# First attention: one accumulating routing job at head 8 in place of two jobs at head 10

## The chip, the cores and the metric

The kernel runs on one core of a Trainium2 chip. The metric is the device time of one execution in microseconds (us), from runs of the whole kernel; the median is taken. A core has five engines with their own instruction queues: TensorE (PE, matmuls; its weight loads are listed as PEld), VectorE (DVE), ScalarE (ACT), GpSimd (POOL) and SyncE (SP, which issues DMAs). They wait for one another through semaphores.

## The reference, cut to what matters

Two transformer layers follow each other, each with a cross attention and a mixture of experts. 16 batches of 100 tokens (256 wide) attend to 361 context rows over 16 heads. What the change touches is the routing between the first attention and the first experts: each token picks its two best of 8 experts.

```python
x = x + jnp.tanh(g_xattn[0]) * _L0_xattn_ref(_layernorm(x), ctx_1024, ctx_1024, ...)
x = x + jnp.tanh(g_ffn[0]) * _L0_ffn_ref(_layernorm(x), ...)
...
    lang_probs = jax.nn.softmax(x @ lang_w.T + lang_b, axis=-1)
    router_logits = x @ router_w.T + router_b + 0.1 * expert_weights
    router_probs = jax.nn.softmax(router_logits, axis=-1)
    top_p, top_i = jax.lax.top_k(router_probs, TOP_K)
    top_p = top_p / top_p.sum(axis=-1, keepdims=True)
    h = gelu(jnp.einsum('bsd,edh->bseh', x, w1) + b1)
    expert_out = jnp.einsum('bseh,ehd->bsed', h, w2) + b2
    return (top_p[..., None] * jnp.take_along_axis(expert_out, top_i[..., None], axis=2)).sum(axis=2)
```

The kernel computes only the experts that were picked. Each token's normalized row is scattered into its expert's rows of a buffer in DRAM, `moe_x`, with room for 1792 rows (CAP) per expert. The row's place is the expert's first row, plus the number of tokens of earlier batches that picked the expert, plus the number of earlier tokens of its own batch that did: its rank.

## The kernel before

The first attention (`attention0`) walks through 8 pairs of batches, in each pair 2 x 16 heads. A step is one head. Each engine has its own program, written out as a chain of steps; there is no scheduler, so the order in the queue is the order in the code, and what an engine is kept from doing it keeps waiting for.

PE does in each step, in this order: the scores of head h (`scores_of`, L845 and L846, which wait for the exponents of head h-2), the turning of the probabilities of head h-2 (L854), the side jobs of the step, and the product with the values of head h-3 (L866). DVE does: at h = 11 and h = 3 the scaling of the finished half of o (`scale_o`, L1038 and L1041), the negated maximum of the scores (L1022), the copy of the turned probabilities (L1029), the reads of the side jobs of the step before, and then pieces of routing and layer norm. ACT does the exponents (L958) and then the first reads of the side jobs of the same step.

Side jobs, listed by `side_jobs0(batch, h, odd)`, make what the heads need: K, Q and V (projections of keys, queries and values, L103 to L105 by `three_pass`), OT (turns o), OP (output projection, h = 9, 24 matmuls), XT (turns the normalized rows), logits (h = 2), and at h = 10, behind a K job, ranks and totals of the batch before the last (`older`). Each job gets the next of three PSUM banks (`RING = 3`), in the order of the list. `plan.before(j)` is the job three places earlier, and PE waits at the head of job j until that one has been read: by DVE if the kind is in the DVE list (K, Q, OT, OP, XT, logits, ranks, totals), else by ACT (V). For K and Q, ACT writes the rounded high part and DVE then the rest (L1056 for K, two instructions; L1065 for Q). So DVE's read of a job of step h stands in DVE's step h+1.

Routing of a batch goes over the steps two batches later. At h = 2 the logits, at h = 5 `choose` on DVE (ends with `both`, L628, one row of 8 per token, 1 where the expert was picked, and frees `hits`), then ranks: `earlier` (a triangle of ones) times `both` gives the count of earlier tokens, L831; totals: all ones times `both` gives the batch's count, L833. DVE adds the running totals `t.base` (`next_slot`) to the ranks (L1090) and the counts to `t.base` (L1092). `place` at DVE's step 11 (`RANKS_AT + 1`) turns ranks into slots (L642 to L646), `share_out` at step 12 makes the two gates (L634 to L637).

POOL's queue in a batch: at h = 6 the base row of the norm (L923), at h = 10 the inverse root of the first layer norm (L909 and L911, `y_rstd`, for which DVE's L1138 at its step 11 waits), at h = 11 three products (L930 to L934), at h = 12 (`SCATTER_AT`) the scatter of the batch before the last, two indirect DMAs (L652), at h = 13 the inverse root of the second norm. DVE's L1145 at h = 14 overwrites the normalized rows that a scatter reads, and waits until the previous scatter has landed.

After the last batch a tail of steps does what is left of the last two batches, 16 steps and then 14, without scores. Then the tile map (`TileMap.make`) takes `t.base` and works out which expert each tile of 256 rows belongs to, and the experts begin.

The odd counts of jobs: in the even batches of a pair the Q half jobs stand at h = 1 and 7; in the odd ones Q jobs stand at h = 3, 5, ... 15, behind the other job of the step. In the first two batches there is no `older`, so neither logits nor ranks nor totals.

Of the kernel before, what the change touches and what calls it, by code (L numbers as in the profile page):

```python
# [17 lines left out]
ALU = mybir.AluOpType  # L18
# [7 lines left out]
H = 16  # L26
DC = D // P
# [84 lines left out]
def allocate_persistent(nc, ctx, t):  # L112
# [19 lines left out]
    t.base = sb("next_slot", [S, E])  # L132
# [9 lines left out]
def prepare(nc, t, dram, inputs):  # L142
    with ExitStack() as ctx:
# [79 lines left out]
        def _(dve):  # L223
# [24 lines left out]
            for e in range(E):  # L248
                dve.memset(t.iota[:, e:e + 1], float(e))
                dve.memset(t.base[:, e:e + 1], float(e * CAP))  # L250
# [38 lines left out]
class Job:  # L289
# [3 lines left out]
    def __init__(self, part, kind, batch, args, step):  # L293
        self.part, self.kind, self.batch, self.args, self.step = part, kind, batch, args, step


def side_jobs0(batch, h, odd):
# [23 lines left out]
    if h == 10:  # L321
        jobs.append(("ranks", older, ()))
        jobs.append(("totals", older, ()))
# [24 lines left out]
PARTS = ("prologue", "first", "middle", "last", "tail")  # L348
PAIR_OF = {"prologue": 0, "first": 0, "last": PAIRS - 1, "tail": PAIRS}


class Plan:
# [3 lines left out]
    def __init__(self, side_jobs, prologue, act_kinds, dve_kinds, ring=RING, tail=1):  # L356
        self.ring, self.tail = ring, tail
        self.kinds = {"act": act_kinds, "dve": dve_kinds}
        self.jobs, count = [], {"all": 0, "act": 0, "dve": 0}
        for part in PARTS:  # L360
            if part == "last":
                for key in count:
                    count[key] += (PAIRS - 3) * self.per[key]
            before = dict(count)
            for where, (kind, batch, args) in self._listed(part, side_jobs, prologue):
                job = Job(part, kind, batch, args, where)
                job.n, job.n_act, job.n_dve = count["all"], count["act"], count["dve"]
                count["all"] += 1
                count["act"] += kind in act_kinds
                count["dve"] += kind in dve_kinds  # L370
                self.jobs.append(job)
            if part == "middle":
                self.per = {key: count[key] - before[key] for key in count}
                assert self.per["all"] % ring == 0

    def _listed(self, part, side_jobs, prologue):
        if part == "prologue":
            return [(None, j) for j in prologue]
        pair = 1 if part == "middle" else PAIR_OF[part]
        return [((local, h), j)  # L380
                for local in range(self.tail if part == "tail" else 2) for h in range(H)
                for j in side_jobs(local, h, local == 1) if 0 <= 2 * pair + j[1] < B]

    def of(self, part, where=None):
        return [j for j in self.jobs if j.part == part and (where is None or j.step == where)]

    def count(self, part, pair, job, who):

        n = {"act": job.n_act, "dve": job.n_dve}[who] + 1
        if part == "middle":  # L390
            return pair * self.per[who] + (n - self.per[who])

        return n + (PAIRS - 3) * self.per[who] if part in ("last", "tail") and job.part == "middle" else n

    def number(self, part, pair, job):

        return pair * self.per["all"] + (job.n + 1 - self.per["all"]) if part == "middle" else job.n + 1

    def before(self, job):

        k = self.jobs.index(job) - self.ring
        return self.jobs[k] if k >= 0 else None

    def latest(self, part, where, kind, *args):

        if isinstance(where, Job):
            known = self.jobs[:self.jobs.index(where)]
        else:
            known = [j for j in self.jobs if PARTS.index(j.part) < PARTS.index(part)
                     or j.part == part and (j.step is None or j.step < where)]  # L410
# [143 lines left out]
class Routing:  # L554
# [5 lines left out]
    def __init__(self, nc, ctx, t, dram, sem):  # L560
# [10 lines left out]
        self.hit, self.both = sb("hit", [S, 2, E]), sb("both", [S, E])  # L571
# [8 lines left out]
    def constants(self, pool):  # L580

        pool.memset(self.all_ones[:], 1.0).then_inc(self.made, 1)
# [2039 lines left out]
```

## Time and profile before

| what | us |
|---|---|
| runs of the kernel, median of 3 | 1775.83 (1771.05 to 1776.0) |
| the profiled execution, its own time | 1771.91 |
| its span, first to last instruction | 1770.2 |
| PE busy in the span | 1492.1 (84%) |
| DVE busy | 1160.1 (66%) |
| ACT busy | 1056.8 (60%) |
| POOL busy | 445.9 (25%) |
| first to last step with scores in the first attention | 80.3 to 827.1 |
| mean granted TensorE clock | 0.919 |

The span starts with the loading and preparation of inputs. The first attention takes the next 750 us, its tail and the tile map lead to the first experts at 882, and the second attention and second experts follow. The granted clock is given as a share of 2.4 GHz: 1.00 is 2.4 GHz, 0.50 is 1.2 GHz, and a number between is a mix over the stretch. In the lists of waits, "A <- B" means that A's engine stood idle before A until B was done. In lists of instructions in order of time, the bracket at the end gives the idle time of the engine just before, in us, and what ended it.

### The profile page before, as it was taken

What the parts mean: (1) busy time and instruction counts of PE and PEld (TensorE: products, weight loads), DVE (VectorE), ACT (ScalarE), POOL (GpSimd) and SP (SyncE); (2) the same over time, 40 slices, a digit from 0 to 9 for tenths busy, and PEclk for the clock granted to TensorE, in tenths of its full rate; (3) what the DMA queues carried; (4) which work ended last, traced back from release to release, by engine and by line L of the source; (5) the groups of instructions that cost most, each with busy time, mean ns of one, the idle gap of its engine ahead of it and who ended that gap; (6) DMA issues with size and microseconds to landing.
All of it is one profiled execution on the core that took longest, in us unless ns stands there. A gap on an engine that the chain in (4) does not pass through costs nothing. (4 is left out here: it accounts for less than half of the span.)

```text
span 1770.2 us, 34342 instructions
## 1 busy us (share of the span) xinstructions
PE 1492.1 (84%) x11776; PEld 1384.4 (78%) x11776; DVE 1160.1 (66%) x2825; ACT 1056.8 (60%) x2626; POOL 445.9 (25%) x466
## 2 busy tenths in 40 slices
PE   1899999999999999998289999513999999839998
PEld 0799888888888888888189999502888888729998
DVE  5577777777777777776344444354677777756665
ACT  3677665656666565653088888401788888722222
POOL 4101111111111111111266656483122221230000
PEclk9899999999999999998599999756899999959999
DMA  5210110011111111000186766213888778332100
GB/s 149 88 33 33 38 37 34 10 37 33 37 38 37 38 37 38 6 6 6 48 285 223 244 236 209 76 54 79 163 140 159 139 139 146 60 115 86 52 25 19
DMA packets 100336, 151.87 MB, mean 86 GB/s; under 512 B 25942, under 2 KB 86942, under 8 KB 99878
## 3 DMA queue, kind: packets, MB, share of 16 engines
q1 hardware_dynamic: 96070, 143.11, 30.5%
q0 software_dynamic: 4096, 6.57, 1.4%
q8 instruction: 97, 1.59, 0.4%
q14 instruction: 73, 0.60, 0.1%
HBM read 124.24 MB, written 41.91 MB: 94 GB/s over the span
## 5 line engine op out<-in xcount | busy, mean ns | idle before, releaser
L958 ACT ACTIVATE a_probs<-a_ps_scores,a_minus_max 100x361 f32<-100x361 f32 x256 | 144.1, 563 | 164.6 <-DVE a_minus_max L1022 161.4
L1022 DVE TENSOR_REDUCE a_minus_max<-a_ps_scores 100x1 f32<-100x361 f32 x256 | 135.9, 531 | 144.3 <-PE a_ps_scores L846 141.0
L1584 DVE TENSOR_REDUCE a_minus_max<-a_ps_scores 100x1 f32<-100x361 f32 x256 | 133.1, 529 | 75.6 <-PE a_ps_scores L1410 73.9
L866 PEld LDWEIGHTS a_ps_o<-a_values,a_probsT 121*100 121x100 f32 x1536 | 174.3, 174 | 7.6 <-issue 1.2
L866 PE MATMUL a_ps_o<-a_values,a_probsT 121*100 121x64 f32 x1536 | 178.4, 254 | 1.4 <-issue 1.1
L1056 DVE SCALAR_TENSOR_TENSOR a_keys<-a_ps_ring,bias_cols,a_keys 64x362 fp32r<-64x362 f32 x256 | 152.2, 595 | 20.7 <-ACT a_keys L971 15.3
L1514 ACT ACTIVATE a_probs<-a_ps_scores,a_minus_max 100x361 f32<-100x361 f32 x256 | 146.8, 575 | 22.4 <-DVE a_minus_max L1584 21.5
L103 PE MATMUL a_ps_ring<-a_wv_hi,a_ctxT_hi 128*121 128x512 f32 (+1 forms) x288 | 120.7, 419 | 31.9 <-DVE a_keys L1056 31.4
L971 ACT ACTIVATE a_keys<-a_ps_ring,bias_cols 64x362 fp32r<-64x362 f32 x256 | 141.9, 554 | 5.8 <-PE a_ps_ring L105 1.7
L979 ACT ACTIVATE a_queries_high<-a_ps_ring,bq_scaled 64x200 fp32r<-64x200 f32 (+1 forms) x288 | 116.1, 403 | 33.5 <-PE a_ps_ring L105 29.7
L103 PE MATMUL a_ps_ring<-a_ctxT_hi,a_wk_hi 128*128 128x362 f32 x320 | 119.5, 373 | 8.0 <-DVE a_keys L1056 5.1
L1419 PE MATMUL a_ps_probsT<-identity,a_probs 100*121 100x100 f32 x768 | 120.5, 265 | 3.1 <-DVE a_probsT L1590 3.0
L1419 PEld LDWEIGHTS a_ps_probsT<-identity,a_probs 100*121 100x121 f32 x768 | 115.7, 186 | 7.1 <-issue 5.8
L854 PE MATMUL a_ps_probsT<-identity,a_probs 100*121 100x100 f32 x768 | 118.9, 263 | 0.0
L1029 DVE COPY a_probsT<-a_ps_probsT 121x300 f32<-121x300 f32 x256 | 117.7, 460 | 1.8 <-PE a_ps_probsT L854 1.8
L854 PEld LDWEIGHTS a_ps_probsT<-identity,a_probs 100*121 100x121 f32 x768 | 117.0, 185 | 0.2
L2457 ACT ACTIVATE e_hidden<-e_ps_hidden,bias_cols 128x400 f32<-128x400 f32 x72 | 42.8, 594 | 119.6 <-PE e_ps_hidden L105 105.1
L1410 PE MATMUL a_ps_scores<-a_keys_stacked,a_queries_stacked 128*100 128x362 f32 x256 | 96.6, 378 | 17.2 <-DMA a_keys_stacked<-keys_scratch 11.2
L104 PE MATMUL a_ps_ring<-a_wv_lo,a_ctxT_hi 128*121 128x512 f32 (+1 forms) x288 | 109.0, 379 | 0.0
L105 PE MATMUL a_ps_ring<-a_wv_hi,a_ctxT_lo 128*121 128x512 f32 (+1 forms) x288 | 108.5, 377 | 0.0
L104 PE MATMUL a_ps_ring<-a_ctxT_lo,a_wk_hi 128*128 128x362 f32 x320 | 106.9, 334 | 0.0
L105 PE MATMUL a_ps_ring<-a_ctxT_hi,a_wk_lo 128*128 128x362 f32 x320 | 105.7, 330 | 0.0
(369 smaller groups left out, 4663.7 us busy)
## 6 DMA issues: line engine op xcount, KB each, us to landing
e_w_raw<-in_moe_w_dram SPq DMA_DIRECT2D x80, 512.0 KB, 6.4
a_keys_stacked<-keys_scratch SPq DMA_DIRECT2D x96, 181.0 KB
moe_x_scratch<-in_ctxT_dram SPq DMA_DIRECT2D x16, 1008.0 KB
a_ctx_raw<-in_ctxT_dram SPq DMA_DIRECT2D x33, 361.0 KB, 7.8
e_gate<-gates_scratch SPq DMA_DIRECT2D x4, 1600.0 KB, 7.3
keys_scratch<-a_kT_hi SPq DMA_DIRECT2D x16, 362.0 KB, 8.0
keys_scratch<-a_kT_lo SPq DMA_DIRECT2D x16, 362.0 KB, 8.7
e_x_rows<-moe_x_scratch SPq DMA_DIRECT2D x20, 256.0 KB, 2.8
```

The costliest lines, as they stand in the source:

```text
L103: pe.matmul(out, left[0], right[0], start=first, stop=False)
L104: pe.matmul(out, left[0], right[1], start=False, stop=False)
L105: return pe.matmul(out, left[1], right[0], start=False, stop=last)
L854: ins = pe.transpose(t_ps[h % 2][0:KR, k * S:(k + 1) * S], probs[h % 4][:, k * KR:(k + 1) * KR], t.ident[0:S, 0:S])
L866: ins = pe.matmul(o_ps[0:S, at:at + dv], pT[h % 2][:, k, :], V[:, k, h, :], start=k == 0, stop=k == KT - 1)
L958: act.activation(probs[h % 4][:, 0:SC], s_ps[h % 2][0:S, 0:SC], ACT.Exp, bias=minus_max[:, h % 4:h % 4 + 1], accum_out=row_sum[:, local, h ...
L971: ins = act.activation(keys[rows, 2 * c + side, :], bank[rows, 0:CM], ACT.Identity, bias=biases["K"][rows, c:c + 1])
L1022: dve.tensor_reduce(minus_max[:, h % 4:h % 4 + 1], s_ps[h % 2][0:S, 0:SC], AX.X, ALU.max, negate=True).then_inc(neg_max, 1)
L1056: ins = dve.scalar_tensor_tensor(out=keys[HALF[1 - side], 2 * c + side, :], in0=bank[rows, 0:CM], scalar=biases["K"][rows, c:c + 1], in1=k ...
L1419: ins = pe.transpose(t_ps[h % 2][0:KR, k * S:(k + 1) * S], probs[h % 4][:, k * KR:(k + 1) * KR], t.ident[0:S, 0:S])
L1514: act.activation(probs[h % 4][:, 0:SC], s_ps[score_bank(local, h)][0:S, 0:SC], ACT.Exp, bias=minus_max[:, h % 4:h % 4 + 1], accum_out=row_ ...
L1584: dve.tensor_reduce(minus_max[:, h % 4:h % 4 + 1], s_ps[score_bank(local, h)][0:S, 0:SC], AX.X, ALU.max, negate=True).then_inc(neg_max, 1)
```

## The change

Head numbers count from 0; "ninth head" is h = 8, "eleventh" h = 10. The two jobs ranks and totals become one, listed at h = 8. Instead of running totals updated from PSUM, DVE keeps `seen`, per token position the sum of `both` over the batches so far; the ranks job then adds up two products in one bank: the triangle times `both`, and all ones times `seen`. The first slots of the experts are a constant (`first_slot`). For the last batch two more matmuls give the final counts, copied to `counts`, from which the tile map starts, one step shorter. `place` goes from DVE's step 11 to 9, `share_out` from 12 to 10, the scatter on POOL from h = 12 to h = 10, ahead of the inverse root of the same step, and the last tail has 13 steps instead of 14.

The number of jobs per pair is no longer a multiple of three, so `Plan` lists the jobs of all pairs one by one instead of counting from one middle pair; this renames arguments throughout and leaves the order of all other jobs as it was, in the second attention too.

```diff
-    t.base = sb("next_slot", [S, E])
+    t.first_slot, t.counts = sb("first_slot", [S, E]), sb("counts", [S, E])
...
-    if h == 10:
+    if h == 8:
         jobs.append(("ranks", older, ()))
-        jobs.append(("totals", older, ()))
...
         pool.memset(self.all_ones[:], 1.0).then_inc(self.made, 1)
+        pool.memset(self.seen[:], 0.0).then_inc(self.made, 1)
         pool.memset(self.earlier[:], 1.0).then_inc(self.made, 1)
-        pool.wait_ge(self.made, 2)
+        pool.wait_ge(self.made, 3)
...
-            return [(local, h) for local in range(2) for h in range(14 if (name, local) == ("tail", 1) else H)]
+            return [(local, h) for local in range(2) for h in range(13 if (name, local) == ("tail", 1) else H)]
...
-        SPLIT_AT, LANG_AT, CHOOSE_AT, RANKS_AT, SCATTER_AT = 14, 3, 5, 10, 12
+        SPLIT_AT, LANG_AT, CHOOSE_AT, RANKS_AT, SCATTER_AT = 14, 3, 5, 8, 10
...
                 elif j.kind == "ranks":
                     pe.wait_ge(routing.hits, b + 1)
-                    ins = pe.matmul(bank[0:S, 0:E], routing.earlier[:], routing.both[:], start=True, stop=True)
-                elif j.kind == "totals":
-                    ins = pe.matmul(bank[0:S, 0:E], routing.all_ones[:], routing.both[:], start=True, stop=True)
+                    pe.matmul(bank[0:S, 0:E], routing.earlier[:], routing.both[:], start=True, stop=False)
+                    ins = pe.matmul(bank[0:S, 0:E], routing.all_ones[:], routing.seen[:], start=False, stop=True)
+                    if b == B - 1:
+                        pe.matmul(bank[0:S, E:2 * E], routing.all_ones[:], routing.both[:], start=True, stop=False)
+                        ins = pe.matmul(bank[0:S, E:2 * E], routing.all_ones[:], routing.seen[:],
+                                        start=False, stop=True)
                 ins.then_inc(job_done, 1)
...
                 elif j.kind == "ranks":
-                    ins = dve.tensor_tensor(routing.rank[:], bank[0:S, 0:E], t.base[:], ALU.add)
-                elif j.kind == "totals":
-                    dve.tensor_tensor(t.base[:], t.base[:], bank[0:S, 0:E], ALU.add).then_inc(job_dve, 1)
-                    dve.wait_ge(job_dve, plan.count(name, pair, j, "dve"))
+                    if b == B - 1:
+                        dve.tensor_copy(t.counts[:], bank[0:S, E:2 * E])
+                    dve.tensor_tensor(routing.rank[:], bank[0:S, 0:E], t.first_slot[:], ALU.add).then_inc(job_dve, 1)
+                    dve.wait_ge(job_dve, plan.count(j, "dve"))
+                    dve.tensor_tensor(routing.seen[:], routing.seen[:], routing.both[:], ALU.add)
                     return
```

In the tile map (`make`), the first step is dropped and the next reads the counts:

```diff
         step, against, along, one = self.step, self.against, self.along, slice(0, 1)
-        step(dve, 1, dve.scalar_tensor_tensor(out=self.rows[:], in0=t.iota[:], scalar=-float(CAP), in1=t.base[:],
-                                              op0=ALU.mult, op1=ALU.add))
         dve.wait_ge(self.made, CAP // TILE + NT)
-        step(dve, 2, dve.tensor_tensor(self.over[:], against(self.rows, CAP // TILE), along(self.steps, E),
+        step(dve, 1, dve.tensor_tensor(self.over[:], against(t.counts, CAP // TILE), along(self.steps, E),
                                        ALU.is_gt))
-        step(dve, 3, dve.tensor_reduce(self.tiles_of[:], self.over[:], AX.X, ALU.add))
```

## Rows read from the trace of the kernel before

**Rows 1.** the page, 40 slices: PE busy and granted clock, in tenths.

```profile
PE   1899999999999999998289999513999999839998
...
PEclk9899999999999999998599999756899999959999
```

**Rows 2.** waits of PE, 157 to 827 us: total, times, longest.

```profile
PE a_ps_ring L103 <- DVE a_keys L1056: 39.4, 26, 2.4
PE a_ps_ring L833 <- DVE a_queries_low L1065: 3.3, 6, 0.6
```

**Rows 3.** PE in order of time, batch 6: start, length (us).

```profile
384.29 0.26 PE L831 MATMUL a_ps_ring<-q_both,q_earlier_tokens 100*100 100x8 f32 x2
...
384.80 0.72 PE L866 MATMUL a_ps_o<-a_values,a_probsT 121*100 121x64 f32 x6
...
388.59 0.78 PE L103 MATMUL a_ps_ring<-a_wv_hi,a_ctxT_hi 128*121 128x512 f32 x1 [2.42 <-DVE a_keys L1056]
```

**Rows 4.** windows: length, busy PE, PEld, DVE, ACT, POOL, clock, DMA.

```profile
102.42:105.00 2.58, 2.58 (x21) 2.26 (x19) 2.48 (x6) 2.46 (x7) 0.00 (x0) 1.00 0.02 6
385.32:392.09 6.77, 4.36 (x20) 3.53 (x19) 4.04 (x13) 1.50 (x4) 2.83 (x5) 0.75 0.00 0
189.06:194.29 5.23, 2.81 (x21) 2.33 (x19) 4.04 (x13) 1.22 (x4) 1.45 (x3) 1.00 0.01 2
141.74:153.50 11.76, 11.54 (x88) 10.55 (x86) 10.37 (x24) 9.35 (x24) 3.02 (x5) 1.00 0.00 1
431.04:448.77 17.73, 14.61 (x92) 13.00 (x90) 11.70 (x34) 9.66 (x24) 5.07 (x7) 0.81 0.05 13
820.12:822.56 2.44, 1.37 (x14) 1.23 (x13) 2.34 (x7) 0.44 (x3) 0.79 (x2) 1.00 0.00 0
141.74:143.93 2.19, 2.19 (x21) 2.19 (x19) 1.53 (x4) 2.13 (x7) 0.00 (x0) 1.00 0.00 0
143.93:147.15 3.22, 3.22 (x27) 2.93 (x25) 3.07 (x9) 1.53 (x5) 0.82 (x2) 1.00 0.00 0
```

**Rows 5.** DVE in order of time, batch 6; last row batch 7.

```profile
380.12 1.20 DVE L1056 SCALAR_TENSOR_TENSOR a_keys<-a_ps_ring,bias_cols,a_keys 64x362 fp32r<-64x362 f32 x2
383.18 0.53 DVE L1022 TENSOR_REDUCE a_minus_max<-a_ps_scores 100x1 f32<-100x361 f32 x1 [1.85 <-PE a_ps_scores L846]
...
385.04 0.18 DVE L1100 BATCH_NORM_AGGREGATE a_mean_var<-a_bn_stats 100x2 f32<-100x6 f32 x1
385.55 0.20 DVE L1038 RECIPROCAL a_row_inv<-a_row_sum 100x8 f32<-100x8 f32 x1 [0.33 <-PE a_ps_o L866]
...
387.33 1.20 DVE L1056 SCALAR_TENSOR_TENSOR a_keys<-a_ps_ring,bias_cols,a_keys 64x362 fp32r<-64x362 f32 x2
...
389.33 0.16 DVE L646 CAST q_slot<-q_slot_f 100x2 uint32<-100x2 f32 x1
...
436.69 1.20 DVE L1056 SCALAR_TENSOR_TENSOR a_keys<-a_ps_ring,bias_cols,a_keys 64x362 fp32r<-64x362 f32 x2
```

**Rows 6.** DVE in order of time, batch 6, share_out.

```profile
393.51 0.14 DVE L634 TENSOR_SCALAR q_odds_sum<-q_odds 100x1 f32<-100x1 f32 x1
...
393.96 0.22 DVE L637 SCALAR_TENSOR_TENSOR token_gates<-q_odds,q_share,tanh_g 100x1 f32<-100x1 f32 x1
```

**Rows 7.** one line's instructions, L652 on POOL: shortest, median, longest in ns.

```profile
L652 POOL DMA_INDIRECT moe_x_scratch<-xnorm_rows,q_slot x32: 984/1044/1269, 196.2 to 865.3; - x32
```

**Rows 8.** DVE and PE in order of time, batch 15 and tail.

```profile
830.75 0.41 DVE L1145 TENSOR_SCALAR xnorm_rows<-x_rows,a_mean_var,a_rstd 100x256 f32<-100x256 f32 x1 [2.41 <-DMA moe_x_scratch<-xnorm_rows,q_slot]
...
841.33 0.50 PE L103 MATMUL a_ps_ring<-a_wo_hi,a_oT_hi 128*100 128x256 f32 x1 [1.28 <-DVE a_oT_lo L1072]
...
842.91 0.17 DVE L628 TENSOR_TENSOR q_both<-q_hit 100x8 f32<-100x8 f32 x1
...
855.75 0.41 DVE L1145 TENSOR_SCALAR xnorm_rows<-x_rows,a_mean_var,a_rstd 100x256 f32<-100x256 f32 x1 [3.68 <-DMA moe_x_scratch<-xnorm_rows,q_slot]
```

**Rows 9.** a window, columns as rows 4, head 3 of batch 7.

```profile
409.90:414.00 4.10, 3.09 (x26) 2.65 (x25) 2.51 (x7) 2.71 (x7) 0.00 (x0) 1.00 0.13 56
```

More of the change, by code:

```diff
@@ L376, in _listed @@
-    def _listed(self, part, side_jobs, prologue):
-        if part == "prologue":
+        self.jobs, n_act, n_dve = [], 0, 0
+        for pair in range(-1, PAIRS + 1):
+            for where, (kind, batch, args) in self._listed(pair, side_jobs, prologue):
+                job = Job(pair, kind, batch, args, where)
+                job.n, job.n_act, job.n_dve = len(self.jobs), n_act, n_dve
+                n_act += kind in act_kinds
+                n_dve += kind in dve_kinds
+                self.jobs.append(job)
@@ L378, in _listed @@
+    def _listed(self, pair, side_jobs, prologue):
+        if pair < 0:
             return [(None, j) for j in prologue]
-        pair = 1 if part == "middle" else PAIR_OF[part]
         return [((local, h), j)
-                for local in range(self.tail if part == "tail" else 2) for h in range(H)
+                for local in range(self.tail if pair == PAIRS else 2) for h in range(H)
                 for j in side_jobs(local, h, local == 1) if 0 <= 2 * pair + j[1] < B]
-    def of(self, part, where=None):
-        return [j for j in self.jobs if j.part == part and (where is None or j.step == where)]
@@ L387, in count, with of @@
[L387 to L397, printed above, removed]
+    def of(self, name, pair, where=None):
+        pair = -1 if name == "prologue" else pair
+        return [j for j in self.jobs if j.pair == pair and (where is None or j.step == where)]
@@ L408, in latest @@
         else:
-            known = [j for j in self.jobs if PARTS.index(j.part) < PARTS.index(part)
-                     or j.part == part and (j.step is None or j.step < where)]
+            pair = -1 if name == "prologue" else pair
+            known = [j for j in self.jobs if j.pair < pair or j.pair == pair and (j.step is None or j.step < where)]
         return [j for j in known if j.kind == kind and j.args[:len(args)] == args][-1]
@@ L870, in part @@
             def part(name, pair):
-                for j in plan.of(name) if name == "prologue" else ():
+                for j in plan.of(name, pair) if name == "prologue" else ():
                     job(name, pair, j)
@@ L995, in part @@
                     split_high(1, 1)
-                    for j in plan.of(name):
+                    for j in plan.of(name, pair):
                         read(name, pair, j)
@@ L1103, in part @@
                 if name == "prologue":
-                    for j in plan.of(name):
+                    for j in plan.of(name, pair):
                         read(name, pair, j)
@@ L1281, in store_keys @@
                 b, k = 2 * pair + batch, batch % 2
-                last = [j for j in plan.of(name) if j.kind == "K" and j.batch == batch][-1]
-                wait_apart(sp, (job_dve, plan.count(name, pair, last, "dve")),
+                last = [j for j in plan.of(name, pair) if j.kind == "K" and j.batch == batch][-1]
+                wait_apart(sp, (job_dve, plan.count(last, "dve")),
                            (kx_in[k], KX_LOADS * (pair + batch // 2)))
@@ L1439, in part @@
             def part(name, pair):
-                for j in plan.of(name) if name == "prologue" else ():
+                for j in plan.of(name, pair) if name == "prologue" else ():
                     job(name, pair, j)
@@ L1548, in part @@
                 if name == "prologue":
[L1549 removed]
+                    for j in plan.of(name, pair):
                         if j.kind == "V" and j.args == (0,):
@@ L1631, in part @@
                 if name == "prologue":
-                    for j in plan.of(name):
+                    for j in plan.of(name, pair):
                         read(name, pair, j)
```

144 lines of the change are left out of this document (65 added, 79 removed).

## The prediction

> **What bounds the kernel now.** I began with the page's slices of the whole span [rows 1]: in the first attention TensorE (PE) is at nine tenths or more in nearly every slice, while the granted clock swings between full and nine or eight tenths. So PE sets the pace there, and a gain can only come from the few places where it stands still or runs at the lower clock. The next view is the waits of PE over the sixteen batches, 157 to 827 us [rows 2]. Nearly all of PE's idle time, 39.4 us in 26 waits, is one pair: a ring job's first matmul (L103) waits for VectorE's (DVE's) read of a key job (L1056). PE's instructions in order of time show where the long ones lie: one in every batch from the third on, 14 in all, 2.41 or 2.42 us each (1.07 in the last), always at the first matmul of the value job at head 11; batch 6 stands for them [rows 3].
>
> The plan says why. The ring has three banks, and each job waits for the read of the job three before it. At head 10 the jobs K, ranks and totals are listed, so the value job V of head 11 has K of head 10 three places before it. DVE reads that K only in its step 11, behind the scaling of o (L1038, L1041), the maximum and the copy of head 11. In batch 6 the K read begins at 387.33 and takes 1.20, and V starts at 388.59, right behind it [rows 3, 5]. The two routing matmuls themselves are short: they lie from 384.29 to 384.80 before the values begin, 0.5 us for both [rows 3].
>
> The third view gives what a stall really costs: windows from one head's first scores matmul to the next one's [rows 4]. Head 11 of batch 0 has no routing jobs: 2.58 us, clock 1.00. Head 11 of batch 6: 6.77 us, PE busy 4.36 of it, clock 0.75. Head 11 of batch 2 has the same idle time, but the clock stayed at 1.00: 5.23 us. So the stall costs 2.65 us by itself and 1.54 more where the granted clock then falls from 2.4 to 1.2 GHz for a while. For odd batches, heads 10 to 13 together: 11.76 us in batch 1 (no routing), 17.73 in batch 7, clock 0.81.
>
> **The change, part by part.**
> Ring order. With ranks one job, at head 8, the order becomes V7, (Q7), K8, ranks, OP9, (Q9), K10, V11, (Q11), OT12, K12. V11 now waits for ranks (even batches) or OP9 (odd), both read by DVE one or more steps before. The 2.4 us stall has no cause left. In the odd batches totals waits for Q9's read at head 10, up to 0.6 us and 3.3 us in all [rows 2]; that goes too, since ranks now waits for V7, which ScalarE read long ago.
>
> Price, even batches 4 to 14, six of them: 6.77 - 2.58 = 4.19 us each [rows 4]. Odd batches 3 to 13, six: 17.73 - 11.76 = 5.97, less the 0.55 us of routing matmuls that batch 1 doesn't have and that only move to head 8, 5.42 each. Batch 2: 5.23 - 2.58 = 2.65. Batch 15 has a short head 11, 2.44 us with 1.07 idle [rows 4]: 1.0.
>
> What is late next. DVE's work moves too: place (L642 to L646) and the rank reads go from step 11 to step 9, share_out (L634 to L637) from step 12 to step 10. Step 9 has room: PE's head 9 holds the 24 matmuls of OP, and DVE, its reads done, stands 1.85 us before the next scores in an even batch [rows 5]. Step 10 hasn't: there share_out lies before the statistics (L1098, L1100), and costs 0.67 us, from 393.51 to 394.18 [rows 6]. Even: statistics end at 385.22 + 0.67 = 385.89 instead of scale_o's start at 385.55 [rows 5], so the K10 read ends 0.34 later than now, 388.53 + 0.34 = 388.87. PE, which now reaches V11 unhindered, comes to K12, whose bank is K10's, at 382.59 (start of head 10) + 2.19 (head 10 of batch 1 [rows 4]) + 2.58 + 1.14 (scores, turning and OT ahead of K12) = 388.50. A wait of 0.4 us is left. Odd: the K read of batch 7 ends at 436.69 + 1.20 = 437.89 [rows 5], 0.33 later with share_out, 438.22; OT12 has K10's bank there, and PE reaches it at 431.04 + 2.19 + 3.22 [rows 4] + 0.86 = 437.31, so it waits 0.96, of which 0.21 was already in batch 1: 0.75 more. At head 9 of an odd batch Q9 gets K8's bank, but OP's 24 matmuls lie before it, and behind the K read DVE stands idle until the scores after them: no wait.
>
> Sum: 6 x (4.19 - 0.4) = 22.7; 6 x (5.42 - 0.75) = 28.0; batch 2, 2.65 - 0.4 = 2.25; batch 15, 1.0. Together 54.0 us. The bounds: no residual wait at all gives 61.5; a residual of 1.5 us in each of the 13 batches, three times the mean taken, gives about 42.
>
> GpSimd (POOL). The scatter goes from behind the layer norm's products (head 12) to ahead of the inverse root of head 10, and in that queue the inverse root waits for two issues, 1.04 us each at the median, longest 1.27 [rows 7]. What waits behind them is y_rstd, then z on DVE (L1138), then everything on DVE. In batch 6 the K8 read ends at 380.12 + 1.20 = 381.3 and slots would follow 0.96 later (as 388.53 to 389.49 now [rows 5]); two issues with their gaps, 2.7 us, end at about 385.0; y_stats comes at 385.9 and z is not reached before 389.2, against an inverse root ready at 386.9 (now it ends 1 us behind the statistics). So POOL has 0.9 us to the statistics and 2.3 more to z: cost nothing. By the Trainium skill, page "SBUF — State Buffer", section "SBUF: two separate sides", a DMA issued from GpSimd can be shut out from writing its descriptors while VectorE holds the shared port, and a 620 ns one took 3100 ns beside a copy; in its new place it lies beside more DVE work. In its present place the longest of 32 issues is 1.27 us, and how it fares beside the fuller step 10 no row shows; that is rival (b).
>
> The end of the stage. In batch 15 DVE stands 2.41 us for the scatter of batch 13 before it may overwrite the normalized rows [rows 8]; the scatter now goes out two heads earlier, -2.2. In the tail ranks of batch 14 stand ahead of OP of batch 15 on PE: OP starts now at 841.33, but the hits that ranks needs are ready at 843.1 [rows 8]. OP is then 2.5 us late, and share_out, 1.0 us there, comes ahead of its statistics. Against that the next normalized rows no longer wait for a scatter (3.68 us for DVE now, where the statistics lay done behind two issues). Net +0.9. The last ranks job has four matmuls instead of two before DVE may read, and one more copy; a pair takes 0.5 us at full clock [rows 3] and the tail is at half, so +0.7 to 1.1, say 0.9. The tail sums to -2.2 + 0.9 + 0.9 = -0.4, bounds -3 and +3. The memset of `seen` lies in POOL's prologue more than 20 us before its first user: nothing. One step less in the tile map: nothing, since the next step waited for POOL's constants.
>
> The profiled execution took 1771.91 us, near the lowest of the three runs (1771.05 to 1776.0, median 1775.83). 1771.9 - 54.0 - 0.4 = 1717.5; against the median it would be 1721. I take 1719.
>
> **The rivals.**
> (a) The stall shrinks but moves to head 12, over 1 us, and the clock still falls once a batch. For it: DVE's step 11 is still the fullest, scale_o, maximum, copy, K read and z, 3.4 us against PE's head 11 of 2.58. Against it: at head 3 of the odd batches PE stands 1.01 us (busy 3.09 of 4.10) and the clock stays at 1.00 [rows 9], and batch 1 passes heads 10 to 13 at 1.00 [rows 4]. Price: what a fallen clock costs at head 11, 1.54 us, times 13, is 20: 1739. By the Trainium skill, page "TensorE: Matmul & The Clock Gate", section "A second HAM failure mode: psum-queue depth-cycling", frequent short pauses between groups of matmuls while cycling through PSUM banks make the clock oscillate; that would be this rival, and rows 9 speak against it.
> (b) Slower than before: the scatter's issues stretch in their new place beside DVE. Up to 2.6 us an issue (3.2 us of room over two) cost nothing. Five times 1.04, 5.2 us, gives 2 x 4.16 - 3.2 = 5.1 us of wait for z per batch, 72 over 14 batches: 1719 + 72 = 1791. Break-even with the gain is at 4.5 us an issue. Against it stands the longest of 1.27 [rows 7].
> (c) The change doesn't do what it says: V11 waits as long for another thing, since DVE is what can't keep up. 1772 to 1776. Against it: in batch 1 the same K, scale_o and Q reads fit with clock 1.00 and 0.2 us idle, and DVE is busy 10.37 of 11.76 us there [rows 4], so full but not over.
>
> **How the numbers follow.** Forecast 0.82; (a) 0.12; (b) 0.03; (c) 0.03. The range: below, no residual wait, 61.5, and the tail's -3: 1707. Above, (a): 1739. What lies outside is (b), (c) and their neighbours. A measurement of this kernel tells about 0.3%, 5 us, from no change: faster 0.94, same 0.03, slower 0.03.
>
> **What would show it.** In the profile after: no idle before L103 at head 11; head 11 at 2.6 (even) and 3.2 us (odd); granted clock 1.00 from the third to the fifteenth batch; waits of 0.4 us before K12 in even and about 1 us before OT12 in odd batches, both put down to L1056; in the tail the ranks matmul waiting for the hits of batch 14 ahead of OP. Wrong would be: a fallen clock in every batch (a), z waiting for POOL's inverse root (b), or V11 with an idle of over 1 us (c).

## The result, and the profile after

| what (us) | before | after |
|---|---|---|
| runs, median of 4 (lowest to highest) | 1773.76 (1771.05 to 1776.0) | 1717.28 (1714.43 to 1718.52) |
| the profiled execution, its own time | 1771.91 | 1718.49 |
| mean granted clock | 0.919 | 0.937 |
| start of the span to the first scores | 80.3 | 82.0 |
| first scores to last scores | 746.8 | 693.5 |
| last scores to the first expert transposition on PE | 54.0 | 49.1 |
| from there to the end | 889.1 | 892.1 |

The ratio of after to before is 0.968, 95% interval 0.9658 to 0.9702: 56 us less. In the profiled executions the span is 53.5 us shorter, of which the loop over the heads gave 53.4. The first and the last row of stretches grew by 4.7 us together. The change adds no work there, and in the kernels of the experiments, which add none either, the first scores come anywhere from 78.9 to 82.4 us and the last stretch takes 888.0 to 892.0.

Line numbers moved: after's L831/L832 are the scores, L840 the turning, L814 to L818 the ranks job, L852 the product with the values, L1042 the K read, L1051 the Q read, L635 the scatter. The page of the kernel after, same slices as [rows 1]:

```profile
span 1716.7 us, 34359 instructions
...
PE   1899999999999999993699999025999998839998
...
PEclk9899999999999999996799999557999999859999
```

The first attention is now nines in both rows down to the tail. The waits of PE over the sixteen batches of after (total, times, longest), against [rows 2]:

```profile
PE a_ps_ring L103 <- DVE a_keys L1042: 8.1, 13, 1.0
PE a_ps_ring L792 <- DVE a_keys L1042: 3.7, 6, 0.6
PE a_ps_ring L814 <- DVE q_both L611: 3.2, 1, 3.2
PE a_ps_ring L814 <- DVE a_queries_low L1051: 2.6, 7, 0.4
PE a_ps_o L852 <- issue: 2.0, 1, 2.0
```

The 39.4 us pair is down to 8.1, and six of its 13 waits are the 1.01 us at head 3 of the odd batches, which were there before [rows 9]; the other seven, 0.3 us each at head 8 of the even batches, were there too. Windows of after, columns as [rows 4]: head 11 of batch 6, head 11 of batch 2, heads 10 to 13 of batch 7, its head 12, then heads 12 and 8 of batch 6, head 11 of batch 15, and from the last scores to the experts:

```profile
371.85:374.41 2.56, 2.56 (x21) 2.25 (x19) 2.46 (x9) 1.18 (x3) 1.05 (x3) 1.00 0.16 47
191.18:193.74 2.56, 2.56 (x21) 2.25 (x19) 2.46 (x9) 1.18 (x3) 1.25 (x3) 1.00 0.20 61
414.05:426.26 12.21, 11.59 (x88) 10.58 (x86) 10.79 (x28) 9.34 (x24) 4.46 (x7) 1.00 0.06 17
419.49:422.87 3.38, 2.76 (x25) 2.59 (x23) 3.25 (x8) 3.32 (x10) 1.35 (x2) 1.00 0.00 0
374.41:377.28 2.87, 2.77 (x24) 2.57 (x23) 2.52 (x6) 1.37 (x6) 1.02 (x2) 1.00 0.00 0
362.01:365.69 3.68, 3.00 (x24) 2.54 (x23) 2.63 (x6) 3.58 (x12) 0.00 (x0) 1.00 0.00 0
768.27:771.65 3.38, 1.37 (x14) 1.23 (x13) 3.21 (x12) 0.80 (x3) 0.80 (x2) 1.00 0.12 33
775.50:824.60 49.10, 13.76 (x95) 12.59 (x93) 19.28 (x86) 3.52 (x13) 10.27 (x41) 0.62 0.07 19
```

Head 11 of batch 6 fell from 6.77 to 2.56 us and PE has no idle time left in it; heads 10 to 13 of batch 7 fell from 17.73 to 12.21 at full clock. The two rows of waits before the ranks job (L814) are new, and so is the long head 8: 3.68 us where before had 2.71. The 2.0 us in the last row stand in batch 15, where before had 1.07.

Two windows of the kernel before, for head 8 of batch 6 and for the stretch behind the last scores, were not among its rows:

```profile
375.88:378.59 2.71, 2.42 (x20) 2.25 (x19) 2.62 (x6) 2.62 (x9) 0.00 (x0) 1.00 0.02 6
827.00:882.00 55.00, 17.40 (x95) 16.12 (x93) 20.11 (x87) 3.52 (x13) 11.93 (x43) 0.55 0.09 26
```

### The profile page after: what moved, and what is told of

Its sections match the earlier page's. It is cut to its first block and busy times, and to the rows that moved or that the text cites. A ratio compares the mean times of both kernels' runs of the same rounds, so it can differ in the third digit from the quotient of the medians.

```text
span 1716.7 us, 34359 instructions
## 1 busy us (share of the span) xinstructions
PE 1465.2 (85%) x11780; PEld 1362.5 (79%) x11780; DVE 1157.1 (67%) x2825; ACT 1053.0 (61%) x2626; POOL 446.4 (26%) x467
## 5 line engine op out<-in xcount | busy, mean ns | idle before, releaser
L852 PE MATMUL a_ps_o<-a_values,a_probsT 121*100 121x64 f32 x1536 | 171.8, 248 | 2.0 <-issue 2.0
L852 PEld LDWEIGHTS a_ps_o<-a_values,a_probsT 121*100 121x100 f32 x1536 | 166.5, 168 | 7.3 <-issue 2.1
L1042 DVE SCALAR_TENSOR_TENSOR a_keys<-a_ps_ring,bias_cols,a_keys 64x362 fp32r<-64x362 f32 x256 | 152.2, 594 | 20.7 <-ACT a_keys L957 15.2
L840 PE MATMUL a_ps_probsT<-identity,a_probs 100*121 100x100 f32 x768 | 118.2, 262 | 0.0
L840 PEld LDWEIGHTS a_ps_probsT<-identity,a_probs 100*121 100x121 f32 x768 | 116.3, 184 | 0.2
L2442 ACT ACTIVATE e_hidden<-e_ps_hidden,bias_cols 128x400 f32<-128x400 f32 x72 | 42.8, 595 | 119.8 <-PE e_ps_hidden L105 119.8
L103 PE MATMUL a_ps_ring<-a_wv_hi,a_ctxT_hi 128*121 128x512 f32 (+1 forms) x288 | 114.3, 397 | 0.9 <-DVE a_kT_lo L1591 0.6
L104 PE MATMUL a_ps_ring<-a_wv_lo,a_ctxT_hi 128*121 128x512 f32 (+1 forms) x288 | 103.4, 359 | 0.0
L105 PE MATMUL a_ps_ring<-a_wv_hi,a_ctxT_lo 128*121 128x512 f32 (+1 forms) x288 | 103.1, 358 | 0.0
```

Of the source, the lines that this page charges most:

```text
L103: pe.matmul(out, left[0], right[0], start=first, stop=False)
L104: pe.matmul(out, left[0], right[1], start=False, stop=False)
L105: return pe.matmul(out, left[1], right[0], start=False, stop=last)
L840: ins = pe.transpose(t_ps[h % 2][0:KR, k * S:(k + 1) * S], probs[h % 4][:, k * KR:(k + 1) * KR], t.ident[0:S, 0:S])
L852: ins = pe.matmul(o_ps[0:S, at:at + dv], pT[h % 2][:, k, :], V[:, k, h, :], start=k == 0, stop=k == KT - 1)
L1042: ins = dve.scalar_tensor_tensor(out=keys[HALF[1 - side], 2 * c + side, :], in0=bank[rows, 0:CM], scalar=biases["K"][rows, c:c + 1], in1=k ...
```

## The experiments

The theory of the prediction: what counts is which job stands three places before another in the ring, and when DVE reads it. The main rival: DVE's step 11 was simply too full, and the change helped by taking routing work out of it. Three more questions follow: what makes the clock fall, what the scatter's new place costs or gives, and what the waits left over are worth. Each kernel ran beside the kernel before, whose median was 1774.1 for the first four and 1775.9 for the rest; ratios are to that. The expectations use the numbers of the runs that were known when each was written.

| kernel | median, us | ratio (95%) | even / odd batch, us | behind the last scores, us |
|---|---|---|---|---|
| before | 1773.76 | 1 | 46.6 / 52.4 | 54.0 |
| after | 1717.28 | 0.968 (0.9658 to 0.9702) | 43.1 / 47.2 | 49.1 |
| e1_merged_at10 | 1721.8 | 0.9702 (0.9682 to 0.9723) | 42.3 / 48.7 | 54.7 |
| e2_two_at8 | 1766.51 | 0.9958 (0.9944 to 0.9972) | 46.8 / 51.8 | 48.3 |
| e3_scatter12 | 1720.71 | 0.9704 (0.9684 to 0.9724) | 43.1 / 47.2 to 47.9 | 56.0 |
| e4_key_last | 1760.84 | 0.9928 (0.9911 to 0.9944) | 44.7 / 51.0 to 53.3 | 53.2 |
| e5_share12 | 1710.49 | 0.9636 (0.9619 to 0.9653) | 42.8 / 47.0 | 48.8 |
| e6_logits_first | 1712.12 | 0.9648 (0.963 to 0.9667) | 43.4 / 46.1 | 47.8 |
| e7_all_three | 1702.28 | 0.9589 (0.9572 to 0.9606) | 42.4 / 45.8 | 48.6 |
| e8_pool_busy_5 | 1717.81 | 0.9674 (0.9645 to 0.9704) | 43.1 / 47.3 | 53.6 |
| e9_pool_busy_10 | 1741.0 | 0.9805 (0.978 to 0.983) | 43.8 / 48.6 | 57.9 |

A batch is the time from its first scores to the next batch's, median of its kind; the last column runs to the experts' first transposition. Both are of the profiled execution.

**One job, but still at head 10.** All of the change except the place:

```diff
-    if h == 8:
+    if h == 10:
         jobs.append(("ranks", older, ()))
...
-        SPLIT_AT, LANG_AT, CHOOSE_AT, RANKS_AT, SCATTER_AT = 14, 3, 5, 8, 10
+        SPLIT_AT, LANG_AT, CHOOSE_AT, RANKS_AT, SCATTER_AT = 14, 3, 5, 10, 12
```

> One job with the accumulating matmuls as after, but listed at head 10 behind the key job, with place, share_out and scatter at their old steps 11, 12 and 12. Theory 'ring order': what counts is that only one job stands between K10 and V11, so that V11 has OP9 (even) or Q9 (odd) three places before it. V11 then waits for nothing, Q11 of the odd batches has K10's bank and waits about 1.6 us, OT12 of the even ones 0.4. Sum against before: 2.25 + 6 x 3.8 + 6 x 4.1 + 1 = 50.7, 1723; up to 1728. Rival 'full step': VectorE's step 11 (scaling, maximum, copy, K read, ranks, place, z) is what held TensorE, and it is as full as before: 1765 to 1774.

1721.8 us. Place and ranks are back in DVE's step 11, and yet head 11 of batch 6 takes 2.57 us. The odd batches pay at the other job: with one job less between them, Q11 has K10 three places before it and waits 1.28 us (1.6 was expected). PE's instruction in batch 7, and the windows of head 11 of batches 6 and 7:

```profile
419.18 0.36 PE L103 MATMUL a_ps_ring<-xnormT_hi,a_wq_hi 128*128 128x200 f32 x1 [1.28 <-DVE a_keys L1042]
```

```profile
370.46:373.03 2.57, 2.57 (x20) 2.26 (x19) 2.38 (x6) 1.43 (x4) 0.79 (x2) 1.00 0.00 0
415.62:420.40 4.78, 3.50 (x26) 2.85 (x25) 4.53 (x15) 1.64 (x5) 0.79 (x2) 1.00 0.00 0
```

So the step was not too full: the rival, which asked for 1765 or more, is out. Merging alone gives nearly the whole gain of the loop: 746.8 became 696.9 us, against after's 693.5.

**Two jobs, but at head 8.** The kernel before with only the places of the change:

```diff
-    if h == 10:
+    if h == 8:
         jobs.append(("ranks", older, ()))
         jobs.append(("totals", older, ()))
...
-        SPLIT_AT, LANG_AT, CHOOSE_AT, RANKS_AT, SCATTER_AT = 14, 3, 5, 10, 12
+        SPLIT_AT, LANG_AT, CHOOSE_AT, RANKS_AT, SCATTER_AT = 14, 3, 5, 8, 10
```

> Ranks and totals stay two jobs with running totals, but both move to head 8, and place, share_out and scatter to steps 9, 10 and 10 as after. Theory 'ring order': OP9 now has K8 three places before it and waits about 1.9 us at head 9 in all 14 batches from the third on; 1717 + 27 = 1744 if the granted clock holds, 1760 to 1775 if it falls behind that wait as it did behind the 2.41 us at head 11. Rival 'full step': the step 11 is as empty as after, so 1717 to 1722.

1766.5 us. K8, ranks, totals, OP9 is now the order, and OP waits for K8's read. Its first matmul in batch 6, and the window of head 9 there:

```profile
381.78 0.36 PE L103 MATMUL a_ps_ring<-a_wo_hi,a_oT_hi 128*100 128x256 f32 x1 [1.94 <-DVE a_keys L1056]
```

```profile
379.00:386.69 7.69, 5.75 (x38) 5.59 (x37) 2.91 (x10) 1.18 (x3) 2.09 (x2) 0.78 0.11 30
```

Head 9 takes 7.69 us where a free one takes 3.99; the clock falls behind it in 11 of the 13 batches 2 to 14. Taking the 0.96 us of ranks and place out of step 11 gained only 0.6 us in the loop: the pause followed the ring order to another head. Of the 7.6 us gained, 5.7 lie behind the last scores, where the early scatter tells (see below).

**The same jobs at head 10 in another order.** The kernel before with K of head 10 listed behind ranks and totals instead of ahead of them:

```diff
-    if h >= 2 and h % 2 == 0:
+    if h >= 2 and h % 2 == 0 and h != 10:
         jobs.append(("K", nxt, (h // 2 - 1,)))
...
         jobs.append(("totals", older, ()))
+        jobs.append(("K", nxt, (4,)))
```

> Before, with one edit: at head 10 the order of the jobs is ranks, totals, K instead of K, ranks, totals. Then V11 waits for the read of ranks, which VectorE would do 1.2 us earlier than K's: about 1.2 us left at V11, and K10 waits for OP9's (even, 0.7) or Q9's read (odd, 1.7) at head 10. Idle in all 1.9 even and 2.9 odd, against 2.4 and 3.1. Theory 'one long pause': the clock falls only behind a single pause of 2 us or more; then the clock stays at 1.00 and the time is 1774 - 20 - 5 = 1750. Rival 'idle in sum': the idle time near head 10 and 11 counts as a whole: the clock falls in the odd batches at least, 1760 to 1772.

1760.8 us, the time that the second theory asked for, but not for its reason: in sum PE stands 2.13 us in the even batches, where the clock held, and 2.29 in the odd ones, where it fell. PE's waiting instructions in batches 6 and 7, and the windows of heads 10 and 11 of batch 6 and of most of heads 10 to 12 of batch 7:

```profile
384.30 0.43 PE L103 MATMUL a_ps_ring<-a_ctxT_hi,a_wk_hi 128*128 128x362 f32 x1 [0.88 <-DVE a_xn_plus_bo L1078]
...
387.97 0.49 PE L103 MATMUL a_ps_ring<-a_wv_hi,a_ctxT_hi 128*121 128x512 f32 x1 [1.25 <-DVE q_rank L1091]
...
430.85 0.34 PE L834 MATMUL a_ps_ring<-q_both,q_all_tokens 100*100 100x8 f32 x2 [1.06 <-DVE a_xn_plus_bo L1078]
431.75 0.67 PE L103 MATMUL a_ps_ring<-a_ctxT_hi,a_wk_hi 128*128 128x362 f32 x1 [0.56 <-DVE a_queries_low L1066]
...
436.78 0.78 PE L103 MATMUL a_ps_ring<-a_wv_hi,a_ctxT_hi 128*121 128x512 f32 x1 [0.67 <-DVE q_rank L1091]
```

```profile
382.29:389.94 7.65, 5.52 (x42) 4.94 (x40) 5.60 (x18) 2.70 (x7) 0.79 (x2) 1.00 0.00 0
428.84:441.63 12.79, 10.50 (x47) 9.43 (x46) 6.73 (x20) 5.07 (x13) 2.98 (x5) 0.61 0.00 1
```

In the even batches the idle time is 2.13 us in two parts, hardly less than 2.42, and the clock stays at 1.00: 44.7 us a batch instead of 46.6. In the odd ones 1.06 and 0.56 come with only the two short matmuls of totals between them (0.34 us), the clock falls to half within or right behind the second, and nothing is gained for sure (51.0 to 53.3). Not only the length of a pause decides: also what stands beside it.

**Only the scatter back to head 12.** After with one number changed:

```diff
-        SPLIT_AT, LANG_AT, CHOOSE_AT, RANKS_AT, SCATTER_AT = 14, 3, 5, 8, 10
+        SPLIT_AT, LANG_AT, CHOOSE_AT, RANKS_AT, SCATTER_AT = 14, 3, 5, 8, 12
```

> After, with the scatter alone put back to head 12 behind the layer norm's products. The theory says that its place costs and gives nothing in the loop (the same waits of TensorE: 0.3 and 0.37 at head 8 even, 0.62 at head 12 odd), and that in batch 15 VectorE again waits 2 to 2.4 us for the scatter of batch 13 before the normalized rows, with the clock falling some 20 us earlier at the tail: 1717 + 4 to 5 = 1722. Rival: the scatter ahead of the inverse root does delay z somewhere and putting it back gains in the loop: 1710 or less.

1720.7 us. DVE's waits, 155 to 777 us, its instruction in batch 6, and the window behind the last scores:

```profile
DVE xnorm_rows L1132 <- DMA moe_x_scratch<-xnorm_rows,q_slot: 7.4, 7, 1.6
```

```profile
380.81 0.41 DVE L1132 TENSOR_SCALAR xnorm_rows<-x_rows,a_mean_var,a_rstd 100x256 f32<-100x256 f32 x1 [1.57 <-DMA moe_x_scratch<-xnorm_rows,q_slot]
```

```profile
775.00:830.00 55.00, 15.08 (x88) 13.91 (x86) 18.57 (x84) 3.48 (x13) 11.30 (x42) 0.57 0.07 19
```

Before, the stall hid this: the layer norm came late enough for the scatter to have landed in all batches but the last. With the stall gone the scatter at head 12 makes DVE wait once a pair, 7.4 us in all; e1_merged_at10 shows the same, 6.5 us. The loop is 1.9 us longer than after's, where the theory expected nothing. And the stretch behind the last scores is 56.0 us instead of 49.1; the clock falls to half 5.3 us behind the last scores instead of 7.9. The column of the table sorts the same way: with the scatter at head 12 it is 53 to 56 us, with it at head 10 it is 48 to 49, but for the two kernels that load POOL, both of which are at half clock from batch 15 on (773.2 and 785.6). The medians show less of it, 3.4 us, and the two ratios overlap: in this execution the start and the end, which vary, were 6.1 us shorter than in after's.

**How much room the scatter has on POOL.** Behind the scatter, ahead of the inverse root, five or ten more instructions of POOL (their results are used by nothing):

```diff
                         routing.scatter(pool, older, t.xn[:])
+                        for k in range(5):   # 10 in e9_pool_busy_10
+                            pool.tensor_tensor(routing.idle[:, k:k + 1], routing.all_ones[:, 0:1],
+                                               t.minus_half[:, 0:1], ALU.pow)
```

> After, with five idle power instructions on GpSimd right behind the scatter's issues, some 3.0 us, ahead of the inverse root; they compute nothing that is used. By the rows of after the inverse root has 0.7 us to the statistics and 1.9 more to z in even batches, 2.2 and 1.9 in odd ones. So 0.4 x 7 = 3 us at most: 1717 to 1720, while ten of them gave 1741. Rival: the 24 us that ten of them cost grow with every microsecond on GpSimd, five cost half: 1729.

> After, with ten idle power instructions on GpSimd right behind the scatter's issues, some 6 us, ahead of the inverse root; they compute nothing that is used. By the rows of after the inverse root has 0.7 us to the statistics and 1.9 more to z in even batches, 2.2 and 1.9 in odd ones. The delay passes that by 3.4 us in even batches and 1.9 in odd ones; VectorE stands before z, with everything behind it, and TensorE takes up about 1 us of it: 7 x 2.4 + 6 x 0.9 = 22, and 3 in the tail: 1742, up to 1760 if the granted clock falls with it. Rival 'room of any size': 1717 to 1722.

1717.8 and 1741.0 us. POOL's ten instructions in batch 6 took 5.23 us, five took 2.65:

```profile
375.41 5.23 POOL L914 TENSOR_TENSOR q_idle<-q_all_tokens,minus_half 100x1 f32<-100x1 f32 x10
```

DVE's waits for the inverse root, 155 to 800 us, with ten and then with five:

```profile
DVE a_xn_plus_bo L1129 <- POOL a_rstd L898: 27.0, 14, 2.8
```

```profile
DVE a_xn_plus_bo L1129 <- POOL a_rstd L898: 0.2, 1, 0.2
```

2.65 us more on POOL cost nothing in the batches (43.1 and 47.3 us), 5.23 cost 27.0 us of waiting on DVE, of which the loop lost 17.7. The room lies between, and POOL's rows of after give it directly: in batch 6 the inverse root starts 0.77 us after POOL came free and ends 1.9 us before z is reached, 2.7 together; in the odd batches 4.2. Rival (b) was worked out from 3.2 us of room, which lies between the two.

The 1741 us for ten came out as expected (1742), but their parts did not: 0.7 us in an even batch and 1.4 in an odd one instead of 2.4 and 0.9, 4.0 in batch 15, where the clock fell, and 8.8 behind the last scores instead of 3. So the agreement of the total is luck. The profiled execution of five is the slowest of its four, 4 us above their median, and lost 2.3 us in batch 15 and 4.5 behind the last scores with its clock fallen; its median shows no such loss.

**The waits left over.** share_out two heads later; then instead the logits job ahead of K at head 2; then both, and at head 7 of the even batches V listed ahead of Q:

```diff
-                        if h == RANKS_AT + 2:
+                        if h == RANKS_AT + 4:
                             routing.share_out(dve, older, brow(older, t.gates))
```

```diff
+    if h == 2:
+        jobs.append(("logits", older, ()))
     if h >= 2 and h % 2 == 0:
         jobs.append(("K", nxt, (h // 2 - 1,)))
...
-    if h == 2:
-        jobs.append(("logits", older, ()))
```

```diff
-    if h in (1, 7) and not odd:
-        jobs.append(("Q", batch, (CH0 - 1, h // 7)))
+    if h == 1 and not odd:
+        jobs.append(("Q", batch, (CH0 - 1, 0)))
...
     if h in (3, 5, 7):
         jobs.append(("V", batch, (1, (h - 3) // 2)))
+    if h == 7 and not odd:
+        jobs.append(("Q", batch, (CH0 - 1, 1)))
```

> After, with share_out alone back at VectorE's step 12. The theory puts the waits left at head 12 down to it (0.43 us more in odd batches, 0.35 in even ones than in the nearest stage without it) and the 2.0 us before the values of head 11 in batch 15: 6 x 0.4 + 7 x 0.35 + 1 + 0.6 in the tail = 6 us off, 1711. Rival: head 12 is held by the K read itself, whatever stands ahead: 1716 to 1718.

> After, with the logits job ahead of the key job at head 2 instead of behind it. The same ring rule as at head 11: the query job of head 3 in odd batches now has the key job of head 2 three places before it and waits 1.00 us; with the logits first it has those, which VectorE reads 1.2 us sooner. Ring theory: head 3 of the odd batches from 4.49 to 3.3 us, 6 x 1.2 = 7 off, 1710. Rival: VectorE's reads come as late in any order, the wait goes elsewhere: 1716 to 1719.

> Both edits above, and at head 7 of the even batches the value job ahead of the query job, so that the ranks job at head 8 has the value job, read by ScalarE, three places before it, and not the query job, whose read by VectorE it waits for 0.37 us. If the three are each what the ring rule says and add up: 6 + 7 + 7 x 0.4 = 16 off, 1701. If VectorE is the next bound, less than the larger of the two single gains and a half: above 1706.

1710.5, 1712.1 and 1702.3 us. With share_out later head 12 falls to 2.53 us in even batches (from 2.87) and 2.82 in odd ones (from 3.38), but head 13 of the odd ones grows from 3.39 to 3.76, since V13 now waits for OT's read. With the logits first head 3 of the odd batches falls from 4.49 to 3.34, while in the even ones head 2 grows from 2.92 to 3.41, head 4 shrinks from 2.88 to 2.52 and head 8 grows from 3.68 to 3.81. With V7 ahead of Q7 head 8 of the even batches falls from 3.68 to 3.23. The loop itself gained 4.2 and 1.9 us in the first two (693.5 to 689.2 and 691.6; the second lost 3.2 in batch 15), the third took it to 679.9. PE's waits of the third, 155 to 765 us:

```profile
PE a_ps_ring L103 <- DVE a_keys L1044: 6.8, 14, 0.5
PE a_ps_ring L103 <- DVE a_oT_lo L1060: 1.7, 6, 0.3
PE a_ps_o L854 <- issue: 1.4, 1, 1.4
```

It beats both kernels, 0.9589 against 0.968. The parts nearly add up (expected 1701): by the medians 6.8 and 5.2 us for the first two, and 3.2 for the third by head 8, against 15.0 for all. The third edit has no run of its own.

## Why the prediction was right

The forecast was 1719 and the result 1717.3. The steps, by the profiled executions:

| term | predicted, us | measured, us |
|---|---|---|
| even batches 4 to 14 | -3.8 each | -3.5 |
| odd batches 3 to 13 | -4.7 each | -5.1 |
| batch 2 | -2.25 | -1.95 |
| batch 15 | -1.0 | +0.2 |
| the loop in sum | -54.0 | -53.4 |
| behind the last scores | -0.4 | -4.9 |
| start and end of the span | 0 | +4.7 |
| span | -54.4 | -53.5 |

**The mechanism held.** V11 waits for nothing, head 11 has the length of the batches without routing, and the clock stays at 1.00 from the first scores to 783.4. Merging alone and moving alone (1721.8 and 1766.5) show that it is the ring order. Merging does nearly all; the place at head 8 then takes 1.5 us off an odd batch, adds 0.9 to an even one, and helps the tail. Rival (a) did not come: in batches 2 to 14 the waits left are up to 1.0 us, and none is followed by half clock. The page of the Trainium skill that it named ("TensorE: Matmul & The Clock Gate", section "A second HAM failure mode: psum-queue depth-cycling") speaks of frequent short pauses. This case's trace does not agree for the pauses of 0.3 to 1.0 us left in batches 2 to 14. Nor is it the case of the kernel before, which had one pause of 2.4 us in a batch, 12 of 13 with half clock beside or behind them.

**What is late next** was named rightly, and sized a little high in the odd batches. Even: the bank of K10 was said to cost 0.4 us, and head 12 is 0.35 longer. Odd: the wait of OT12 was said to be 0.96 (its own times, 438.22 and 437.31, give 0.91) and is 0.62. The read of K10 was to end 0.33 us later than before, and in batch 7 it ends 6.87 us behind the first scores of head 10 where before it was 6.85. Share_out took 0.59 us and not 0.67, and DVE began the reads of the step 0.12 earlier; the rest stays open. PE's instruction in batch 7 of after:

```profile
420.98 0.56 PE L792 MATMUL a_ps_ring<-identity,a_o_rows 100*128 100x100 f32 x4 [0.62 <-DVE a_keys L1042]
```

Heads 10 to 13 are thus 0.45 above batch 1 instead of 0.75. Head 8 of the odd batches grew by 0.34, not by the 0.55 taken. Together 0.5 more gained than said.

**A wrong step: ranks waits for V7.** In odd batches it does. In the even ones the list of head 7 puts Q ahead of V, so three places before ranks stands Q7, which DVE reads late. Seven times in all; batch 6 of after:

```profile
364.79 0.34 PE L814 MATMUL a_ps_ring<-q_both,q_earlier_tokens 100*100 100x8 f32 x2 [0.39 <-DVE a_queries_low L1051]
```

Head 8 is 0.42 us longer than before's 2.71 and the 0.55 of the routing matmuls together, 2.9 us in seven batches. The prediction wrote "V7, (Q7)" for both kinds of batches, where the list has Q7, V7 in the even ones. e7_all_three gives it back.

**A misread wait: batch 15.** Its head 11 was said to lose the 1.07 us of idle time, which the prediction counted among the waits of the value job, "14 in all". There are 13 of those. The 1.07 us of batch 15 stand before another instruction, the product with the values of head 8, and the change does not take them away but makes them 2.01. The kernel before, then after:

```profile
822.04 0.71 PE L866 MATMUL a_ps_o<-a_values,a_probsT 121*100 121x64 f32 x6 [1.07 <-issue]
...
771.13 0.71 PE L852 MATMUL a_ps_o<-a_values,a_probsT 121*100 121x64 f32 x6 [2.01 <-issue]
```

The product with the values of head 8 needs the bank that scale_o empties, and the program makes it wait for that (`o_scaled`). Scale_o now stands behind the read of OP, share_out and the statistics, and at head 11 of this batch there are no side jobs to cover it. That "issue" hides this wait is argued from the program and the order of DVE's queue. The runs bear out share_out's part: with share_out at step 12 the pause is 1.07 us in e1_merged_at10 and 1.43 in e5_share12, and with it at step 10 it is 2.01 in e2_two_at8 and e3_scatter12 too.

**A term mis-sized: the tail.** Three parts were worked out, two of them rightly: the last ranks job with four matmuls costs 0.8 us (said 0.9); OP of batch 15 stands behind the ranks job that waits for the hits of batch 14, as said, the second instruction below. The rest:

```profile
776.70 0.41 DVE L1132 TENSOR_SCALAR xnorm_rows<-x_rows,a_mean_var,a_rstd 100x256 f32<-100x256 f32 x1 [0.19 <-POOL a_rstd L897]
...
785.91 0.48 PE L814 MATMUL a_ps_ring<-q_both,q_earlier_tokens 100*100 100x8 f32 x2 [3.18 <-DVE q_both L611]
...
798.50 0.41 DVE L1132 TENSOR_SCALAR xnorm_rows<-x_rows,a_mean_var,a_rstd 100x256 f32<-100x256 f32 x1 [1.00 <-POOL a_rstd L897]
```

The scatter's 2.41 us became 0.19 [rows 8], as said (2.2). But the clock stays at 1.00 until 7.9 us behind the last scores instead of falling 1.8 us behind them, and so the hits of batch 14 come 10.1 us behind the last scores and not 15.8: 5.7 gained where 2.2 was counted. From the hits to the next normalized rows it is 12.91 us against 12.84: the 2.6 us by which OP is later are paid back by the scatter that no longer stands ahead of the inverse root (3.68 then, 1.00 now), so +0.1 instead of +0.9. The prediction counted waits in the tail and no clock. What the clock is worth there can be read from the two kernels that load POOL: from the start of the normalized rows of batch 15 to the hits of batch 14 after takes 8.9 us, before took 12.2, and these two, with the scatter early but the clock already at half, take 13.1 and 12.8. e3_scatter12, with the scatter alone put back, loses all of it.

The +4.7 of start and end happened to cancel the tail's gain, so the agreement of the total with 1717.5 is closer than that of its terms, and is in part luck. What makes the start and the end vary between executions was not tried. The largest gain of the prediction, with no wait left, sums to 61.3 us by its own terms and not to 61.5; the bound of 1707 stays.

**POOL.** "Cost nothing" was right. The scatter's issues in after (shortest, median, longest in ns) and the queue of batch 6:

```profile
L635 POOL DMA_INDIRECT moe_x_scratch<-xnorm_rows,q_slot x32: 988/1046/1269, 189.1 to 808.9; - x32
```

```profile
369.71 1.10 POOL L635 DMA_INDIRECT moe_x_scratch<-xnorm_rows,q_slot  x1 [9.30 <-DVE q_slot L629]
...
372.87 0.22 POOL L895 TENSOR_SCALAR a_var_eps<-a_mean_var 100x1 f32<-100x1 f32 x1 [0.77 <-DVE a_mean_var L1087]
373.18 0.58 POOL L897 TENSOR_TENSOR a_rstd<-a_var_eps,minus_half 100x1 f32<-100x1 f32 x1
```

The durations are those of [rows 7], and the second issue of batch 6 (371.1 to 372.1) lies wholly beside DVE's work, which has no gap from 370.3 to the end of head 11. The page "SBUF — State Buffer" of the Trainium skill, section "SBUF: two separate sides", gives the fivefold time for a DMA beside a DVE `tensor_copy`, and ties it to DVE instructions in a two-port mode. Beside this issue DVE adds up from PSUM and works on 100 x 1 numbers, so the trace shows no stretching here and is no test of what the page says. The room to z was put at 2.3 us and is 1.93: z was taken to start at 389.2, though the K10 read ends at 388.87 in the same sum, and z follows 0.04 us behind that read in after. What the prediction did not see is that the move is worth something in itself, once the loop is shorter (e3_scatter12).

## What to carry to other kernels

In a ring of n banks write out the real order of jobs, for each kind of batch apart, and ask of each job what stands n places before it, and how far down its reader's queue that read lies: adding, taking out or swapping one job of 0.3 us re-pairs all the others, for 3.2% here. Moving the jobs without merging them gave 0.4%, and most of that came from the tail and not from the ring. When a stall goes, look again at every wait that it used to hide, the write-after-read waits on DMAs among them, and give the tail its own sum, with its clock.

## What was not expected of the hardware

The clock does not go by the longest pause. In the profiled executions it fell from 1.00 to 0.50 behind single pauses of 2.41 and of 1.94 us, and at 1.06 and 0.56 with 0.34 us of work between them; it stayed at 1.00 through 0.88 and 1.25 with 2.4 us of work between, through a single 1.28, and, in batch 2 of the kernel before, through a 2.42 like all the others; in e2_two_at8 two of its 13 pauses of 1.94 had no half clock behind them. Each fall cost 1.5 us in even batches. In the odd batches of before the records show 6.8 us of half clock and in the even ones 3.4. There the clock fell only 0.8 us into the 2.41 us pause, with the 0.56 us wait of totals 1.6 us before it, so the two cases are not the same. And the 2.01 us pause in batch 15 was followed by half clock in e2_two_at8, e6_logits_first (from 764.2, which is its 3.2 us lost there) and both kernels that load POOL, but not in after and e3_scatter12. Why the same pause is answered in different ways stays open; each kernel has one profiled execution.

An instruction of POOL on 100 x 1 numbers that raises to a power takes 0.52 us, so ten of them are as long as five scatter issues (1.05 us each).
